# Queries of a cross-attention in seven half-block products instead of eight, with value weights rounded on ScalarE

## The edit

The queries of the first group (four heads, two token halves) are made whole, in a block of eight between the keys and the first quarter. Queries of the other seven groups are made one group ahead, in 14 rounds of two heads: seven products of half blocks (6 matmuls of 512 columns each) in place of four query products of 12 matmuls. A round takes four quarters, with two products in the first three and one in the fourth. GpSimd makes the sums of weights (and, once, of tokens), ScalarE rounds the halves, VectorE makes the low halves and adds the products up out of one PSUM bank, and the queries go to DRAM and come back two quarters before they are used. The last group thus makes no queries. The rounding of the value weights goes from VectorE to ScalarE (high halves, ahead of the exponentials of every fourth quarter) and GpSimd (low halves). In the last group the copy of the values out of PSUM goes from ScalarE to VectorE, and `low_half` stands before the turn. The scores and the softmax of the first quarter stand inside the block of first queries, ahead of the rest of the token sums. The feed-forward weights are loaded in the last group instead of at the start.

```diff
-FIRST_SPLITS = {1: (8, 10), 2: (10, 12)}
+LOOPED = G0 + PER_GROUP
+PER_LOOP = 2 * GROUP
...
+Q_STEP = [("A11", "A12"), ("S2", "S3"), ("A22", "S1"), ("S4", None)]
+Q_SLOT = {"A11": 0, "A12": 1, "S2": 2, "S3": 3, "A22": 0, "S1": 1, "S4": 2}
+Q_OLD = {"A11": ("A22", 1), "A12": ("S1", 1), "S2": ("S4", 1), "S3": ("S3", 1), "A22": ("A11", 0), "S1": ("A12", 0),
+         "S4": ("S2", 0)}
+Q_TAKEN = {"A12": "c1", "S2": "C11", "S3": "u2", "A22": "u3", "S1": "C21", "S4": "u4"}
+QP = XH // 2 - 2
 TAKEN = ["c1", "C11", "u2", "u3", "C21", "u4", "C12"]
+ORDER_LOOP = [(h, "v", h) for h in range(GROUP)] + [(GROUP + h, "o", h) for h in range(GROUP)]
 ORDER = sorted((i, m, h) for m, s in SLOT.items() for h, i in enumerate(s))
...
+def step(g, q):
+
+    return 2 * g + (q - 1) // GROUP, Q_STEP[(q - 1) % GROUP]
+
+
+def next_halves(g, q):
+
+    r, names = step(g, q + 1) if q < 8 else (2 * g + 2, Q_STEP[0])
+    return (r, names) if not isinstance(r, int) or r < QP else (r, ())
...
+            def value_weights(g):
+
+                for h in range(GROUP):
+                    pos = LOOPED + h
+                    pool.wait_ge(w_hi, PER_LOOP * g + pos + 1)
+                    nc.gpsimd.tensor_tensor(w_r["v"][:, 1, h, :], ring[:, slot_of(pos), :],
+                                            w_r["v"][:, 0, h, :].bitcast(F32), ALU.subtract).then_inc(w_lo, 1)
...
+            def query_hi(name, r):
+
+                if name[0] == "S":
+                    act.wait_ge(qs_raw, 4 * r + int(name[1]))
+                else:
+                    u = int(name == "A22")
+                    act.wait_ge(qw_ld[u], 16 * r + 16)
+                old, back = Q_OLD[name]
+                if isinstance(r, int) and r < back:
+                    act.wait_ge(xq_mm, 8)
+                else:
+                    act.wait_ge(q_mm, 7 * (r - back) + KEY_HALF[old] + 1)
+                nc.scalar.activation(q_w[:, Q_SLOT[name], 0, :], q_raw(name), ACT.Copy).then_inc(qw_hi, 1)
+
+            def query_first(r):
+                act.wait_ge(q_mm, 7 * r + 1)
+                if isinstance(r, int) and r == 0:
+                    act.wait_ge(xq_st[0], 32)
+                else:
+                    act.wait_ge(q_st["C12"], 16 * r)
+                nc.scalar.copy(q_x, J0[:, :]).then_inc(q_c1, 1)
...
+            def value_halves(g, c):
+
+                act.wait_ge(xv_mm, c + 4)
+                for s in range(GROUP):
+                    pos = LOOPED + s
+                    act.wait_ge(w_ld[slot_of(pos)], landed(pos) + PER_LOOP // RING * 16 * g)
+                    nc.scalar.activation(w_r["v"][:, 0, s, :], ring[:, slot_of(pos), :], ACT.Copy).then_inc(w_hi, 1)
+
+            def quarter(g, q, back, tail=False):
+                c = 8 * g + q
+                making = not (isinstance(g, int) and g == GROUPS - 1)
+                if q == GROUP and making:
+                    value_halves(g, c)
+                if not (isinstance(c, int) and c == 0):
+                    probabilities(c)
+                if making and q and step(g, q)[1][0] == "A11":
+                    query_first(step(g, q)[0])
                 if back:
                     head_hi_out(c - 1)
-                if isinstance(c, int) and c == 1:
-                    first_quarters_split(*FIRST_SPLITS[c])
-                queries(c + 1)
+                if making:
+                    r, names = next_halves(g, q)
+                    for name in names:
+                        if name:
+                            query_hi(name, r)
+                if isinstance(c, int) and c == 0:
+                    token_hi("T4", 1, tx_raw_rdy, 14)
                 if not tail:
...
+                    if not (isinstance(c, int) and c == 0):
+                        moves(c)
+                    if making:
+                        act.wait_ge(xv_mm, c + 5)
+                        u = (q // GROUP + 1) % 2
+                        if isinstance(c, int) and c < GROUP:
+                            act.wait_ge(tx_lo, (6, 6, 6, 8)[c])
+                        nc.scalar.copy(vals[:, u, q % GROUP, :], J1[:, :]).then_inc(xv_sb, 1)
+                if isinstance(c, int) and c < 2:
+                    token_hi("T3", c, t3_raw, 3 * c + 3)
...
+            def query_sum(name, r):
+
+                def put(m, dst, a, with_=None):
+                    if with_:
+                        dve.wait_ge(q_dv, 7 * r + KEY_SUMS[with_])
+                    nc.vector.tensor_tensor(dst, a, J0[:, :], ALU.add).then_inc(q_dv, 1)
+
+                dve.wait_ge(q_mm, 7 * r + KEY_HALF[name] + 1)
+                first = isinstance(r, int) and r == 0
+                if name == "A12":
+                    dve.wait_ge(q_c1, r + 1)
+                    if first:
+                        dve.wait_ge(xq_st[2], 32)
+                    else:
+                        dve.wait_ge(q_st["C21"], 16 * r)
+                    put("C11", q_z, q_x)
+                elif name == "S2":
+                    put("u2", q_x, q_x)
+                elif name == "S3":
+                    if first:
+                        dve.wait_ge(xq_st[1], 32)
+                    else:
+                        dve.wait_ge(q_st["C22"], 16 * r)
+                    put("u3", q_y, q_x, "u2")
+                elif name == "A22":
+                    dve.wait_ge(q_st["C11"], 16 * r + 16)
+                    put("C21", q_z, q_y, "u3")
+                elif name == "S1":
+                    put("C22", q_y, q_y)
+                    put("u4", q_x, q_x)
+                elif name == "S4":
+                    put("C12", q_x, q_x, "u4")
...
-                    if isinstance(c, int) and c == 1:
-                        low_half(c)
-                    if isinstance(c, int) and c == 2:
-                        group_rest(*FIRST_SPLITS[c])
+                    if making and step(g, q)[1][0] != "A11":
+                        query_sum(step(g, q)[1][0], step(g, q)[0])
...
+                end = isinstance(g, int) and g == GROUPS - 1
+                if back and (q == GROUP or end):
+                    low_half(c)
                 if turn:
                     turn_blocks(c)
-                if back and not (isinstance(c, int) and c == 1):
+                if back and q != GROUP and not end:
                     low_half(c)
                 if turn:
                     own_blocks()
-                if isinstance(c, int) and c == 1:
-                    group_rest(*FIRST_SPLITS[c])
+                if turn and end:
+                    dve.wait_ge(xv_mm, c + 5)
+                    dve.wait_ge(xv_sb, c + 4)
+                    nc.vector.tensor_copy(vals[:, (q // GROUP + 1) % 2, q % GROUP, :], J1[:, :]).then_inc(xv_sb, 1)
 
             def low_half(c):
                 dve.wait_ge(xo_hi, c)
                 nc.vector.tensor_tensor(r_o[:, 1, :], TX[:, :], r_o[:, 0, :].bitcast(F32), ALU.subtract)\
...
+            def quarter_end(g, q):
+
+                if isinstance(g, int) and g == GROUPS - 1:
+                    return
+                r, names = next_halves(g, q)
+                for name in names:
+                    if name:
+                        query_lo(name, r)
+                if q and step(g, q)[1][1]:
+                    query_sum(step(g, q)[1][1], step(g, q)[0])
...
-                def split(m, s, ahead=0):
-
-                    j = SLOT[m][s]
-                    pos = G0 + PER_GROUP + j
-                    _, _, hi, low = group_item(j)
-                    dve.wait_ge(w_ld[slot_of(pos)], landed(pos) + PER_GROUP // RING * 16 * (g - ahead))
+                def split(s, ahead=0):
+
+                    pos = LOOPED + GROUP + s
+                    hi, low = w_r["o"][:, 0, s, :], w_r["o"][:, 1, s, :]
+                    dve.wait_ge(w_ld[slot_of(pos)], landed(pos) + PER_LOOP // RING * 16 * (g - ahead))
+                    dve.wait_ge(w_lo, PER_LOOP * (g - ahead) + pos)
                     nc.vector.tensor_copy(hi, ring[:, slot_of(pos), :]).then_inc(w_hi, 1)
-                    split_lo(pos, PER_GROUP * (g - ahead), hi, low, D)
+                    split_lo(pos, PER_LOOP * (g - ahead), hi, low, D)
 
                 later = not isinstance(g, int) or g > 0
                 last = isinstance(g, int) and g == GROUPS - 1
...
                         adds = (8 * g, 1)
                     elif q == GROUP + 1:
                         adds = (8 * g + GROUP, 0)
-                    if q == 4 and not last:
-
-                        dve.wait_ge(xv_mm, c + 4)
-                        for s in range(GROUP):
-                            split("v", s)
                     if q == GROUP + 1 and not later:
 
                         dve.wait_ge(xo_add, HB)
-                    quarter(c, q, True, True, adds)
+                    quarter(g, q, True, True, adds)
+                    if isinstance(c, int) and c == 1:
+                        third_sum(1)
+                        token_lo("T3", 1, 8)
+                    quarter_end(g, q)
                     if q == 1 and later:
```

(156 more changed lines are left out.)

248 lines of the change are left out of this document (197 added, 51 removed).

## The computation

```python
x = x + attn(layernorm(x))                       # conv, 16 heads, blocks of 128 tokens
# cross-attention: x (8,128,512), ctx (8,128,512), 32 heads of 128
h = rmsnorm(layernorm(x)) * ln_weight
q = (h @ w_q.T).reshape(b, 128, 32, 128)         # w_q, w_k, w_v: (4096, 512)
k = (ctx @ w_k.T).reshape(b, 128, 32, 128)
v = (ctx @ w_v.T).reshape(b, 128, 32, 128)
score = where(mask, einsum('bqhd,bkhd->bhqk', q, k) + position_bias, -inf)
p = where(mask, softmax(score), 0)
x = layernorm(x) + einsum('bhqk,bkhd->bqhd', p, v).reshape(b, 128, 4096) @ w_out.T   # + outer x
x = x + ffn(layernorm(x))                        # routed low-rank adapters
```

## Where the time went without the edit

| | us |
|---|---|
| time, median of 3 (lowest to highest) | 1005.9 (1005.43 to 1006.47) |
| the profiled execution: its time / its span | 1005.54 / 1003.1 |
| granted TensorE clock, as a share of full speed | 1.0 |
| busy in the span: PE, DVE, ACT, POOL | 988.7, 681.6, 598.2, 248.4 |
| busy in the 100 us from 500 to 600: PE, DVE, ACT, POOL | 100.00, 65.86, 69.08, 11.76 |
| busy in the 10 us from 954 to 964: PE, DVE, ACT | 9.46, 8.03, 5.99 |
| mean of one POOL subtraction into rounded halves, 128x512 | 1.29 |
| mean of one DVE addition out of PSUM, 128x512 | 0.68 |

### One profiled run, no edit

The page is one execution under the profiler, slowest core; times in us unless marked ns, Lnnn a source line. Parts: engine busy times, 40 slices in busy tenths (PEclk is TensorE's granted clock), DMA queues, the critical chain, the costliest instruction groups (busy, mean ns, idle before and its releaser), DMA issues.

```text
span 1003.1 us, 17423 instructions
## 1 busy us (share of the span) xinstructions
PE 988.7 (99%) x5340; PEld 828.2 (83%) x5340; DVE 681.6 (68%) x2136; ACT 598.2 (60%) x1925; POOL 248.4 (25%) x268
## 2 busy tenths in 40 slices
PE   8999998999999999999999999999999999999998
PEld 7877776788888888888888888888888888888885
DVE  7337788798888658566666765755765856766465
ACT  3127767534344386676766676767676767676542
POOL 2606624665556301010101110111101010101000
PEclk9999999999999999999999999999999999999999
DMA  8201101354444333122222211321321221221002
GB/s 269 64 22 43 54 11 44 119 196 169 158 169 156 137 127 100 49 74 67 82 63 75 71 53 45 110 65 42 101 67 52 89 70 50 85 62 32 22 12 84
DMA packets 52594, 84.17 MB, mean 84 GB/s; under 512 B 7232, under 2 KB 14400, under 8 KB 52544
## 3 DMA queue, kind: packets, MB, share of 16 engines
q1 hardware_dynamic: 49680, 82.33, 25.8%
q10 hardware_dynamic: 2864, 1.22, 0.5%
HBM read 64.65 MB, written 18.87 MB: 83 GB/s over the span
## 4 chain that ended last, share of the span: by engine, by line
PE 92%; DVE 2%; ACT 2%; DMA 1%; issue 1%; POOL 1%; SPq 0%; POOLq 0%; DVEq 0%; ACTq 0%
PE bank L1417 25%; PE bank L1418 24%; PE bank L1419 24%; PE bank L1661 5%; PE bank L1679 5%; PE bank L1511 2%; PE bank L1550 2%; PE bank L1520 1%; PE bank L1744 1%; ACT pt L846 1%; PE bank L1760 1%; DMA sc<-in_conv_w 1%; DMA ring<-in_ctx_t 1%; PE bank L1425 1%; ACT sc L813 0%
## 5 line engine op out<-in xcount | busy, mean ns | idle before, releaser
L846 ACT COPY pt<-blocks 32x128 f32<-32x128 f32 x720 | 213.6, 297 | 15.3 <-DVE blocks L1270 6.3
L457 POOL TENSOR_TENSOR bm<-maskb,pb 128x512 f32<-128x512 bf16 x64 | 75.4, 1178 | 548.8 <-DVE nmx L1234 548.8
L813 ACT ACTIVATE sc<-sc,nmx 128x128 f32<-128x128 f32 x256 | 99.8, 391 | 113.9 <-DVE nmx L1234 113.8
L1234 DVE CUSTOM_DVE_ANT_0 sc<-bank,bm 128x128 f32<-128x128 f32 x256 | 58.9, 286 | 79.0 <-issue 77.7
L1417 PE MATMUL bank<-r_x,r_a 128*128 128x512 f32 x256 | 105.1, 411 | 0.0
L1417 PE MATMUL bank<-r_q,r_o 128*128 128x512 f32 x256 | 100.4, 392 | 0.5 <-DVE r_o L1263 0.5
L1418 PE MATMUL bank<-r_x,r_a 128*128 128x512 f32 x256 | 100.0, 390 | 0.0
L1419 PE MATMUL bank<-r_x,r_a 128*128 128x512 f32 x256 | 99.9, 390 | 0.0
L1417 PE MATMUL bank<-r_q,r_c 128*128 128x512 f32 x256 | 99.8, 390 | 0.0
L1419 PE MATMUL bank<-r_q,r_o 128*128 128x512 f32 x256 | 99.7, 389 | 0.0
L1418 PE MATMUL bank<-r_q,r_o 128*128 128x512 f32 x256 | 99.6, 389 | 0.0
(11 more groups left out here) (243 smaller groups left out, 2303.1 us busy)
## 6 DMA issues: line engine op xcount, KB each, us to landing
ring<-in_xv SPq DMA_DIRECT2D x32, 256.0 KB, 2.6
ring<-in_xk SPq DMA_DIRECT2D x32, 256.0 KB, 2.9
kt<-keys SPq DMA_DIRECT2D x32, 256.0 KB, 2.6
ring<-in_xq SPq DMA_DIRECT2D x32, 256.0 KB, 3.8
ring<-in_xo SPq DMA_DIRECT2D x32, 256.0 KB, 3.7
kt_b<-keys SPq DMA_DIRECT2D x32, 256.0 KB, 2.7
ring<-in_ctx_t SPq DMA_DIRECT2D x16, 256.0 KB, 2.7
keys<-sc SPq DMA_DIRECT2D x16, 256.0 KB, 2.0
```

The lines of the kernel that those rows point to most:

```text
L457: nc.gpsimd.tensor_tensor(bm[:, q % 2, :, :], maskb[:, HB * n:HB * n + HB, :], pb[:, h, :].unsqueeze(1).broadcast_to((P, HB, P)), ALU.add)\
L813: nc.scalar.activation(t, t, ACT.Exp, scale=-1.0, bias=nmx[:, 0, b:b + 1], accum_out=sums[:, 0, b:b + 1]).then_inc(xs_exp, 1)
L846: ins = nc.scalar.copy(pt_b[j * SQ:(j + 1) * SQ, :, i * SQ:(i + 1) * SQ], turned_in[i * SQ:(i + 1) * SQ, j, :, :])
L1234: nc.vector.tensor_tensor_reduce(scb[:, b, :], SX[:, b * P:(b + 1) * P], bm[:, q % 2, b, :], -1.0, BIG, ALU.add, ALU.min, nmx[:, 0, b:b + ...
```

## A guess before measuring

The prediction took TensorE, busy without a gap in the steady stretch, to bound the kernel. Its sum was 1005.9 - 19.0 (fewer matmuls) + 10.5 (last group's idle time) + 2 (border) = 999.5 us, 8 times in 10 between 995 and 1004.

## On the chip

The kernel needs nearly the same time, 0.46% more.

| | before | after |
|---|---|---|
| time, median (6 runs each), us | 1005.57 | 1010.3 (1009.38 to 1010.77) |
| ratio, 95% interval | | 1.0046 (1.0034 to 1.0057): slower |
| profiled execution: its time / its span, us | 1005.54 / 1003.1 | 1010.12 / 1008.0 |
| matmuls | 5340 | 5256 |
| busy PE, DVE, ACT, POOL, us | 988.7, 681.6, 598.2, 248.4 | 978.3, 756.8, 623.8, 354.2 |

A forecast was written before the change was run, and what follows sets the result against it.

The forecast's parts named there:

- one term of 2 us: At the border, token sums, first roundings and moves compete, for about 2 us; the only 2 us in the sum.
- 14 rounds of six matmuls fewer: Steady stretch: every fourth quarter loses six matmuls, about 1.36 us; 14 rounds give 19.0 us, nearly all expected in groups 0 to 6.
- The fear that one PSUM bank and the way through DRAM would make every quarter wait: ScalarE and VectorE miss their slot by 0.4 us a quarter, adding 22 us, about 1021 us; slower by over 0.2%: 0.08.
- the last group gives back about 10.5 us: Last group and tail: six query products (16.3 us) no longer fill TensorE's waits, leaving about 10.5 us of idle time.
- 7.9 was forecast: Last group: first exponential to end of moves takes 7.9 us on ScalarE, above the 7.2 us TensorE has left per quarter.
- at the border ... about 2 us: At the border, token sums, first roundings and moves compete, costing about 2 us.
- just in time, which may cost 2 us in all: Value weights' low halves on GpSimd, four of 1.29 us, are just in time, which may cost 2 us in all.
- both small terms: The border's competition, about 2 us, and the value weights' low halves on GpSimd, which may cost 2 us in all.

## Looking back

### Why the prediction was wrong

Forecast were 999.5 us and a gain of 6.4; measured were 1010.3 us and a loss of 4.7 (ratio 1.0046, 1.0034 to 1.0057). The mechanisms of the gain and of the largest loss were right. Of the two smaller losses, the one at the border stood in the sum at a quarter of its size, and the one in the steady stretch was named, with 2 us, but was not in the sum, which has one term of 2 us and not two (its terms give 999.4).

**Right: what the change saves.** The step was 14 rounds of six matmuls fewer, 19.0 us. The trace has 84 matmuls fewer, and a quarter with one product lasts 8.61 us for 9.97. The fear that one PSUM bank and the way through DRAM would make every quarter wait did not come true: quarters with two products last 9.97 us, before 9.96.

**Right in its mechanism: the last group gives back about 10.5 us.** The queries are made one group ahead, so six products (16.3 us) are missing in the last group. Its quarters then last 7.88 us, as the exponentials, the turn and the moves on ScalarE allow (7.9 was forecast), where TensorE has work for 7.2. In the tail the output projection waits 1.56 and 2.55 us for VectorE. The trace gives 8.8 us up to the last head. With six idle products put back at the old places, 16.3 us of matmuls, the kernel took only 5.8 us more by the medians, and by the traces the last group took 7.5 us more, so 8.8 us fit into room that stood empty. Some 1.6 of these 8.8 us are the clock: a quarter in the tail lasted 11.73 us with 3.4 us at 1.2 GHz, and 10.15 us behind the same wait in a kernel whose clock stayed at 1.0. The profiled execution spent a further 1.5 us after the last head, of which 1.4 lie behind the last addition, while the data go out. None of the six edited kernels' traces has it, so it is not put down to the change. That all of it together comes near the forecast 10.5 is in part chance.

**Wrong: "at the border ... about 2 us".** It cost 8.3 us. The step said that token sums, first roundings and moves compete, and gave no row for the 2 us. Until the new products can start, GpSimd's sums, the roundings and VectorE's share form one chain, and its links are slow: a sum on VectorE with both operands in SBUF took 1.77 us while GpSimd was adding and 0.69 us when it was not; GpSimd's own took 1.6 us for 1.3. The first product in the new form waited 4.87 us for the end of that chain, the next one but one 2.46 us more, and the clock fell to 1.2 GHz for about 3.4 us behind the first wait. With GpSimd's 14 token sums left out the kernel took 1003.54 us, 6.8 us less, and the trace of it is 5.1 us shorter at the border, without the first wait. The 2.46 us were another thing, a matter of order: a small low half stood on VectorE behind one that waited for ScalarE. With that order changed alone the wait was gone, quarter 2 took 10.39 us for 12.70, and the kernel took 1006.51 us.

The Trainium skill (SBUF — State Buffer, "Who interferes with whom") states that a VectorE instruction with two SBUF inputs contends with a GpSimd instruction that reads SBUF, and that one with at most one SBUF input, outside the 2-port modes, does not. The trace agrees on both: 1.75 us for 0.69 on the normalisation, whose two operands lie in SBUF, and 0.68 us as ever on the low half of the output, which reads one from PSUM, beside a GpSimd addition. The trace of before had the slowing too, in a row that the forecast did not use:

```profile
181.83 1.61 DVE L1137 TENSOR_TENSOR r_q<-qt,r_q 128x512 fp32r<-128x512 f32 x1 [0.26 <-ACT r_q L741]
```

At that time GpSimd ran two additions, from 181.60 to 184.59 us.

**Wrong: the value weights' low halves are "just in time, which may cost 2 us in all".** The steady stretch gave back 5.4 us, and the sum had nothing for it. Moving that rounding from VectorE to GpSimd makes VectorE's normalisation, in the middle of the softmax chain, 1.06 us longer in every eighth quarter, just when the quarter is the short one. Such a quarter lasts 9.3 us for 8.6, seven times. With GpSimd's subtractions all but left out it lasted 8.6 us again, the stretch was 4.7 us shorter, and the kernel took 1004.63 us. The step looked for GpSimd's own lateness and missed what GpSimd does to its neighbour.

**The sum as measured.** The main cause of the loss is that what the change moved off VectorE and added on GpSimd hinders VectorE exactly where TensorE waits for it. Two pieces of GpSimd's work, the token sums at the border and the value weights' low halves, cost 5.1 and 4.7 us by the traces, 9.8 together. With both left out the kernel took 998.87 us (ratio 0.9941), faster than before and 11.4 us less than the change; the profile of that run is also 2.9 us shorter in the tail, which is not their doing. The last group's loss of about 10 us was foreseen and is why these 9.8 decided the sign: 19.0 saved, 10.2 given back in the last group and at the end, 8.3 at the border, 5.4 in the steady stretch. The range, up to 1004, left no room for both small terms to be short at once.

**Open.** Leaving the token sums out removes both their length and the mutual slowing, so no run shows the two apart. An estimate from the trace of another run favours the slowing. There the halves of the first product were moved ahead of the last token sums, and the kernel gained nothing by it (1008.05 us): waits of 1.51 and 3.41 us took the place of the 4.87. The seven rows of VectorE's work before the second of them took 12.2 us, where the same operations take 4.9 us beside an idle GpSimd. The difference of some 7 us is more than both waits. It is an upper bound: GpSimd's last sum ended at 375.3 us, and what is made of it would still have had to wait for that sum. Open is also where the 1.5 us behind the last head come from.

### What to carry to other kernels

Before work goes to GpSimd because it is idle, look at what VectorE does at that time: if it has both operands in SBUF and stands in the chain that TensorE waits for, price it at its slowed length, which any earlier stretch of the trace with both engines busy shows. Work that is made one group ahead leaves the last group without it, so its saving ends where the filler is missed; price the last group and the tail by the chain of the other engines. A block of preparations that must end before a product starts is a chain of its own: add up its links, not its engines' busy shares.

### What the runs showed of the hardware that was not expected

- With additions back to back on both, VectorE and GpSimd both take longer: 0.69 to 1.77 us on VectorE, 1.29 to 1.61 us on GpSimd, 128x512 and two SBUF operands each. Where VectorE's normalisation came in the middle of GpSimd's subtractions, these kept their 1.3 us and the normalisation took 1.75; the GpSimd addition that followed took 1.65 us for 1.17. Even a VectorE operation of four columns took 0.52 us for 0.16, and ended when GpSimd's subtraction ended (724.76 and 724.75 us). These rows look like waiting in turn rather than like a lower rate; no run tests that by itself.
- Waits of the same length can cost differently. In the tail TensorE waited 2.54 or 2.55 us before the same projection in the changed kernel and in five of the six edited ones. In the changed kernel the clock then fell to 0.50 for 3.4 us and quarter 61 lasted 11.73 us; with GpSimd's token sums and value subtractions left out the clock stayed at 1.0 and it lasted 10.15 us; with VectorE's work of quarter 1 in another order the clock stood at 0.50 for 6.8 us and it lasted 12.96 us. The ten executions each of four edited kernels spread over 3.3 to 4.4 us, where those of the kernel before spread over less than 2; the six of the changed kernel itself spread over 1.4. That the clock causes the spread is not shown.
